# Second image's first thirty channels loaded in steps 7 to 11, their statistics in steps 9 to 16, its weights three steps later

**Trace summary.** One profiled execution on the slowest core, in us unless ns is written; L12 is line 12 of the kernel. 1 busy time (PEld: TensorE's weight loads), 2 busy tenths in 40 slices (PEclk: granted clock), 3 DMA queues, 4 the chain that ended last, 5 costly groups with the idle time before them and its releaser, 6 DMA issues.

```text
span 423.4 us, 15447 instructions; the slowest of 8 cores (416.3 to 423.4 us)
## 1 busy us (share of the span) xinstructions
PE 393.3 (93%) x5972; PEld 296.7 (70%) x5972; DVE 361.0 (85%) x1082; ACT 286.5 (68%) x625; POOL 125.8 (30%) x163
## 2 busy tenths in 40 slices
PE   0499998998999999999999998999999999999995
PEld 0378997986777677665666974556677778877775
DVE  3667976968999979899989999799799889889866
ACT  1266777669786576677688875687777787877511
POOL 1124226123441223232224232133243333332330
PEclk9999999999999999999999998999999999999999
DMA  7898966779999667689989879899999999999777
GB/s 189 222 288 207 313 177 169 191 200 250 258 248 241 169 171 173 161 199 223 233 177 245 193 194 247 191 201 239 261 240 223 245 221 246 237 237 263 149 144 202
DMA packets 88110, 91.42 MB, mean 216 GB/s; under 512 B 8920, under 2 KB 73766, under 8 KB 88038
## 3 DMA queue, kind: packets, MB, share of 16 engines
q1 hardware_dynamic: 83814, 77.26, 71.1%
q0 software_dynamic: 4224, 13.18, 17.6%
HBM read 64.58 MB, written 25.82 MB: 214 GB/s over the span
## 4 chain that ended last, share of the span: by engine, by line
PE 74%; DVE 10%; ACT 4%; issue 4%; SPq 4%; DMA 2%; POOL 2%; ACTq 0%; DVEq 0%; POOLq 0%
PE bank L993 36%; PE bank L945 15%; PE bank L896 3%; PE bank L925 3%; PE bank L898 3%; PE bank L897 3%; PE bank L870 2%; SPq L569 2%; PE bank L914 1%; PE bank L871 1%; PE bank L872 1%; DMA arena<-constant_planes 1%; DMA arena<-in_x 1%; SPq L724 1%; PE bank L954 1%
## 5 line engine op out<-in xcount | busy, mean ns | idle before, releaser
L993 PE MATMUL bank<-tb,u 96*32 96x256 f32 x3456 | 199.4, 379 | 0.8 <-DVE tb L1843 0.8
L993 PEld LDWEIGHTS bank<-tb,u 96*32 96x32 f32 x3456 | 131.3, 109 | 55.7 <-issue 1.3
L945 PE MATMUL bank<-arena,cur_w 128*32 128x256 f32 x768 | 95.8, 382 | 5.4 <-issue 3.1
L1467 POOL TENSOR_TENSOR arena<-arena 128x256 f32<-128x256 f32 x64 | 50.0, 782 | 162.5 <-ACT arena L1254 161.0
L945 PEld LDWEIGHTS bank<-arena,cur_w 128*32 128x32 f32 x768 | 48.1, 109 | 32.0 <-issue 8.6
L1254 ACT ACTIVATE arena<-bank 128x512 f32<-128x512 f32 x64 | 38.1, 596 | 45.9 <-PE bank L954 45.7
L954 PE MATMUL bank<-arena,cur_freq 101*32 101x256 f32 x512 | 67.7, 383 | 0.0
L1300 ACT ACTIVATE dr<-bank,cur_bf 64x256 f32<-64x256 f32 x128 | 60.2, 470 | 3.1 <-PE bank L968 0.9
L1309 ACT ACTIVATE dr<-arena 32x256 f32<-32x256 f32 x128 | 52.9, 413 | 6.1 <-POOL arena L1467 1.6
L1442 POOL DMA_DIRECT2D arena<-in_x x49 | 39.3, 953 | 14.3 <-DVE arena L1809 8.1
L1825 DVE SCALAR_TENSOR_TENSOR arena<-dr 96x256 f32<-96x256 f32 x65 | 27.9, 429 | 17.1 <-ACT dr L1309 16.2
(11 more groups left out here) (217 smaller groups left out, 708.6 us busy)
## 6 DMA issues: line engine op xcount, KB each, us to landing
out<-arena SPq DMA_DIRECT2D x24, 384.0 KB, 3.8
arena<-in_x POOLq DMA_DIRECT2D x23, 384.0 KB, 6.6
planes<-turn_planes SPq DMA_DIRECT2D x32, 256.0 KB, 3.3
arena<-in_x SPq DMA_DIRECT2D x32, 256.0 KB, 6.0
arena<-planes SPq DMA_DIRECT2D x32, 256.0 KB
arena<-in_x SPq DMA_DIRECT2D x124, 64.0 KB, 4.7
arena<-planes SPq DMA_DIRECT2D x62, 128.0 KB, 5.1
arena<-in_x SPq DMA_DIRECT2D x17, 384.0 KB, 7.1
```

The costliest lines, as they stand in the source:

```text
L945: last = mm(ps_c0[2 * odd * G:(2 * odd + 1) * G, 0:2 * N], cur_w0[n % 2][:, dw, odd, :], here[:, :, dw:dw + N], start=(dw == 0), stop=(dw ...
L993: last = mm(bank[j * G:(j + 1) * G, w * 2 * N:(w + 1) * 2 * N], u2[:, m, dw, third * G:(third + 1) * G], tb[:, quarter_slot(g, quarter), m ...
L1467: pool.tensor_tensor(sq[:, 0, :], sq[:, 0, :], sq[:, 1, :], ALU.add).then_inc(sum_sb, 1)
```

**Starting point.**

| what | value |
|---|---|
| median of the timed runs | 426.61 us |
| the profiled execution: time, span of its slowest core | 425.19 us, 423.4 us |
| TensorE (PE) busy | 393.3 us, 93% |
| VectorE (DVE) busy | 361.0 us, 85% |
| ScalarE (ACT) busy | 286.5 us, 68% |
| GpSimd (POOL) busy | 125.8 us, 30% |
| share of PE in the chain that ended last | 74% |
| statistics of `held`, first and last start | 45.4 and 180.2 us |
| loads into `held`, first and last issue | 33.4 and 146.1 us |

**Reference program.**

```python
def _gn(v, G=32, eps=1e-5):                      # 32 groups of 3 channels
    g = v.reshape(B, G, C // G, H, W)
    return ((g - mean(g)) / sqrt(var(g) + eps)).reshape(v.shape)

# x: (16, 96, 128, 128) f32;  out = x + conv(_gn(x))
x_0, x_05, x_1 = v[:, :32], v[:, 32:64], v[:, 64:]
# each third has a gate computed by a small MLP from the channel means of its image
x_0  = conv3x3(x_0, conv0_w * Y0) + conv0_b
alpha = 0.1 + 0.8 * sigmoid(mlp(mean(x_05)))
Fre  = frft2d(x_05, F(alpha), F(alpha))          # complex, F(alpha) made for every image
Mix  = conv1x1([Fre.real, Fre.imag], conv05_w * Y) + conv05_b
IFRFT = abs(frft2d(Mix, F(-alpha), F(-alpha))) / (128 * 128)
mix  = conv1x1([rfft2(x_1).real, rfft2(x_1).imag], conv1_w * Y1) + conv1_b
x_1  = irfft2(mix)
out  = conv3x3([x_0, IFRFT, x_1], conv2_w) + conv2_b
```

**Patch.** The five cuts of the second image's first thirty channels are loaded at steps 7, 8, 9, 10 and 11; they were loaded at steps 1, 3, 5, 7 and 9. Their fifteen statistics are taken two at a step in steps 9 to 16 (one in the last); they were taken one at a step in steps 4 to 7 and two at a step in steps 8 to 13. The four statistics of other channels that are left at step 0 stay in steps 0 to 3. All later parts of the second image's weights move by three steps, as LATER_SUMS goes from 14 to 17, and `keep_weights(1)` from step 26 to step 29.

```diff
-LATER_SUMS = 14
+LATER_SUMS = 17
 PAIR_AT = -BETWEEN
 CONJ_AT = -7
 EARLY = 6
-REST_AT = {1: 0, 3: 1, 5: 2, 7: 3, 9: 4}
+REST_AT = {7: 0, 8: 1, 9: 2, 10: 3, 11: 4}
+REST_FROM = 9
...
             def later(t):
 
-                more = (*HELD_PAIRS[sum(HELD_STATISTICS.values()):], *range(0, G - 2, 2))
-                at_ = t if t < 8 else 8 + 2 * (t - 8)
-                for channel in more[at_:at_ + (1 if t < 8 else 2)]:
+                rest = range(2 * (t - REST_FROM), 2 * (t - REST_FROM) + 2) if t >= REST_FROM else ()
+                more = (*HELD_PAIRS[sum(HELD_STATISTICS.values()) + t:][:1],
+                        *(2 * pair for pair in rest if 2 * pair < G - 2))
+                for channel in more:
                     statistics(1, channel)
                 if t == LATER_SUMS:
                     sums(1)
```

**Predicted.** TensorE was taken to set the pace where the change acts, busy nearly all of each ten microseconds. From 426.6 us, less 0.7 for its waits, plus 0.1 at the change of images, came 426.0 us, range 423.0 to 429.3 us.

**After the run.** Slower: a run takes 0.7% more time than it did.

The changed kernel takes 428.84 us (median of 20 runs) against 426.16 us for the kernel before (median of 20), a ratio of 1.007 with a 95% interval of 1.0047 to 1.0093. That is slower by 0.7%, or 2.7 us at the medians. Its profiled execution took 427.07 us, with a span of 425.3 us on the slowest core; before, 425.19 and 423.4 us. Medians here are of all executions of a comparison, ratios of the undisturbed ones alone, since some executions of any of these kernels fall into a slower state, so a median and a ratio may differ a little.

The account below looks back on a forecast made before the run.

Parts of the forecast that it names:

- The gain from moving the loads: Steps 0 to 9: TensorE's 1.0 us wait for something not shown may go wholly or in part; counted as 0.7 us.
- The wait of ScalarE for the late weights: Change of images: weights follow step 29's last window, about 257.7 us; ScalarE, normalising strip 32 at 255.36 us, waits some 2.3 us.
- The failed step: Strip 32: evictions of step 31 end near 261 us, TensorE starts at 261.93 us anyway; wait mostly hidden, 0.1 us counted.
- the sum: Whole kernel: 426.6 us less 0.7 us won early plus 0.1 us at the change of images, giving 426.0 us.
- That only the order of VectorE's work changes: Step 29: VectorE has no idle time and only its order of work changes, so the weights come about 257.7 us.
- The strongest way to the other side: Strip 32: ScalarE's stop delays evictions and strip input, TensorE pays 3 us, nothing won earlier: 429.5 us; no separate chance given.

**Why the prediction was wrong.**

The main cause is that the second image's weights come three steps later. VectorE finishes them 4.6 us after ScalarE asks for them, ScalarE's evictions of strip 31 stand behind that wait, and TensorE stands still for 3.2 to 3.4 us before strip 32 on all eight cores; then its granted clock is at half speed for 3.4 or 6.8 us on seven of them. With the chain put three steps later and nothing else changed, the kernel takes 433.6 us against 427.6 us (ratio 1.018), with the same two losses, 4.7 us in strips 31 and 32 together (4.8 us in the changed kernel). With the chain one step earlier than in the changed kernel, loads and statistics as changed, it takes 425.4 us against 425.9 us (ratio 1.0013, interval 0.9973 to 1.0053): no loss clear of the noise.

- **The gain from moving the loads was put at 0.7 us; whether it came is not shown.** It was read from one wait of TensorE on one core, at 110 to 120 us beside full DMA engines. That wait is gone, and strips 3 and 4 take 9.5 us in place of 9.9 us over eight cores; but strips 0 to 13 as a whole take 87.3 us, and 87.2 us before. With the five loads put back to steps 1 to 9 in the changed kernel the ratio to the kernel before goes from 1.007 to 1.0125, some 2.3 us at this size, with intervals that overlap; these traces show 1.7 us in strips 0 to 13 (89.0 and 87.3 us), nearly all in strips 3 and 4. Against that stands that the kernel before with the chain alone put later, which is the same up to strip 13, took 88.5 us for strips 0 to 13 where the kernel before took 87.2 us. So the change may win something early; it surely loses more later.

- **The wait of ScalarE for the late weights, put at 2.3 us, was mis-sized twice.** It is 4.6 us. The weights were taken to be ready when VectorE ends its windows of step 29, at 257.7 us; those ended at 257.4 us, but writing the weights takes it until 258.4 us. And ScalarE asked for them at 253.8 us and not at 255.4 us, since TensorE and ScalarE ran ahead in strips 14 to 30. With the chain alone put later these strips take 76.0 us, as in the changed kernel (75.9 us) and less than before (76.7 us), so this comes with the late chain itself.

- **The failed step is that TensorE takes up strip 32 at 261.93 us anyway, so that the wait is hidden and costs 0.1 us.** That time was one core's, with a wait of 2.1 us of its own; on that core TensorE began strip 32 at 261.51 us in the changed kernel, and the wait grew only to 3.2 us. In the kernel before, strip 31 takes 4.6 us over eight cores, of which 3.9 us is work, so on average 0.7 us stood there to hide anything. In the changed kernel it takes 7.3 us. The wait of the slowest core in one execution was read as a property of the program.

- **The clock was left out of the sum.** Filling TensorE's wait with 3.3 us of matmuls that nobody reads leaves the start of strip 32 where it was, keeps the clock at full speed there on all eight cores, and shortens strip 32 from 7.9 to 5.7 us; the ratio to the kernel before falls from 1.007 to 1.0026. The length fits too: in the changed kernel the cores with 3.4 us at half clock took 7.2 to 7.3 us for strip 32, those with 6.8 us took 8.9 to 9.0 us, some 1.5 and 3.3 us over 5.7. The Trainium skill, "TensorE: Matmul & The Clock Gate", section "Part 1: The HAM clock gate", says that the throttled state is the default and that activity releases it; the trace agrees in so far as the clock fell at this place on seven cores where TensorE stood idle, and on none where the wait was filled. The same page, section "Terms", puts the penalty at the throttled time times the share of clock withheld. By that rule, as an estimate, 3.4 and 6.8 us at half speed cost 1.7 and 3.4 us; the 1.5 and 3.3 us measured come near it.

- **That only the order of VectorE's work changes hid a second wait.** With the weights written one step earlier, and the rest as changed, ScalarE's wait falls to 0.5 us, but TensorE still waits 2.5 to 2.7 us, now for the flip of strip 32, the copies in step 30 by which VectorE reverses that strip. Two links of the chain of weights, 1.0 and 1.1 us, now stand between its flips of strips 30 and 32, where it has only 0.2 us of idle time: 10.7 us pass between them in the changed kernel, 8.6 us before. The flip then ends 5.7 us after TensorE began strip 31, in place of 3.5, and strip 31 is 3.9 us of work. Taking 2.8 us of VectorE's work out of steps 22 to 28 as well (four reversing copies left out) did not bring the flip back (6.0 us): room must be made between the two flips.

- **The strongest way to the other side named the right wait.** It was that ScalarE's stop holds back bank evictions and TensorE pays 3 us at strip 32, with nothing won earlier: 429.5 us (426.6 and 3 are 429.6). The trace shows this stop and this wait (2.8 us more in strip 31). The clock, another 2.0 us, was not in it, and 0.8 us won in strips 14 to 30 works against both, so that 428.84 us came out so near is partly luck.

**What to carry to other kernels.**

A chain of small links beside a busy pipeline has its deadline at the step of the first reader and of everything in that reader's queue behind it. Count back from there through each engine, with the time of the last link added, and leave a step or more. Read how much slack there is on all cores, not on the one that was slowest. A wait of TensorE of 3.3 us cost two thirds as much again here, since the half clock behind it took 2.2 us on average; a stop that can't be removed may be worth filling.

**What the runs showed of the hardware.**

How often the clock falls goes roughly with the length of the wait before strip 32, and is not fixed by it. Of six cores that waited 2.0 to 2.1 us in the kernel with the chain one step earlier none lost clock, but in the kernel before the one that waited 2.1 us did. Of eight that waited 2.5 to 2.7 us, in the kernel with the weights alone written one step earlier, six did; of eight that waited 3.2 to 3.4 us in the changed kernel, seven. The stretch at half clock was 3.4 or 6.8 us in the changed kernel, and up to 10.2 us in the others, so neighbours with the same program and the same wait differ by 3 us and more in this strip alone.

The clock also fell outside this place: behind a wait of 2.9 us for the constant planes, near 102 us, one core of the changed kernel ran at half clock for 3.4 us, while a core with the weights alone written one step earlier kept its clock behind a wait of 2.5 us there.

An addition of 96x128 on VectorE takes 0.27 to 0.29 us, or up to 0.86 us. Counted over the eight cores of the eight profiles here, 975 of 10,368 took over 0.5 us. Each of these began while an addition or subtraction of GpSimd was running and ended 0.14 to 0.16 us behind it; none that began at another time took longer than 0.29 us. Not every one that meets GpSimd is held up: 415 that began in the same way took 0.29 us or less. VectorE counts as busy in that time, so a busy share doesn't show it.
